# Two graph layers on one core: edges loaded in two parts, weight bounds from ScalarE's sums, steps of row groups set between a tile's products

**Profile.** The page is one execution under the profiler, slowest core; times in us unless marked ns, Lnnn a source line. Parts: engine busy times, 40 slices in busy tenths (PEclk is TensorE's granted clock), DMA queues, the critical chain, the costliest instruction groups (busy, mean ns, idle before and its releaser), DMA issues.

```text
span 1697.1 us, 28307 instructions
## 1 busy us (share of the span) xinstructions
PE 1522.2 (90%) x7956; PEld 809.8 (48%) x7957; DVE 1065.1 (63%) x1940; ACT 434.5 (26%) x839; POOL 577.5 (34%) x1520
## 2 busy tenths in 40 slices
PE   1884899995979899998999999979999999999998
PEld 1341445553545454454545545424554645546445
DVE  6836566435987786777777768269835555455442
ACT  3461545431112222222222222145300202002000
POOL 1121542332656686666767767100000000000000
PEclk9795899997999999999999999999999999999999
DMA  7020243118455665575656666683240332303102
GB/s 270 2 105 19 65 143 59 28 33 165 99 116 123 141 140 137 128 162 133 139 137 135 141 141 146 139 321 102 86 128 7 123 96 73 118 29 110 61 1 73
DMA packets 411407, 185.64 MB, mean 109 GB/s; under 512 B 376803, under 2 KB 393719, under 8 KB 411270
## 3 DMA queue, kind: packets, MB, share of 16 engines
q1 hardware_dynamic: 411270, 184.03, 42.1%
HBM read 76.45 MB, written 77.11 MB: 90 GB/s over the span
## 4 chain that ended last, share of the span: by engine, by line
PE 55%; DVE 14%; issue 8%; SPq 8%; DMA 7%; ACT 2%; DVEq 2%; POOLq 2%; POOL 1%; ACTq 1%
PE pair L1488 20%; PE pair L1543 12%; PE pair L1339 10%; PE pair L1406 7%; SPq L419 5%; PE pair L1351 5%; DMA a_scratch<-area 4%; DVE slots L861 2%; DVE slots L864 2%; DVE slots L865 2%; DVE area L910 1%; DVE slots L859 1%; POOLq L599 1%; SPq L440 1%; DMA wstage<-c_scratch 1%
## 5 line engine op out<-in xcount | busy, mean ns | idle before, releaser
L1406 PE MATMUL pair<-h,area 128*128 128x512 f16 x2400 | 556.1, 386 | 1.8 <-issue 1.4
L1406 PEld LDWEIGHTS pair<-h,area 128*128 128x128 f16 x2400 | 236.3, 99 | 267.2 <-issue 23.4
L1488 PE MATMUL pair<-area,h 128*128 128x500 f16 x1600 | 339.3, 374 | 7.8 <-DVE h L1025 7.8
L1351 PE MATMUL pair<-slots 128*128 128x240 f16 x1632 | 208.6, 275 | 99.4 <-DVE slots L865 66.5
L602 POOL CAST fbuf<-etab 128x12 f16 (+2 forms) x640 | 196.2, 306 | 199.3 <-DVE slots L865 127.5
L1488 PEld LDWEIGHTS pair<-area,h 128*128 128x128 f16 x1600 | 155.3, 97 | 191.0 <-issue 9.6
L1351 PEld LDWEIGHTS pair<-slots 128*128 128x128 f16 x1632 | 159.3, 100 | 161.0 <-DVE slots L865 68.9
L1137 ACT ACTIVATE area<-pair 128x320 f32<-128x320 f32 x160 | 69.9, 437 | 630.6 <-PE pair L1351 455.4
L859 DVE TENSOR_TENSOR slots<-iota_r,fbuf 128x640 f16<-128x640 f16 x200 | 103.4, 517 | 179.2 <-PE pair L1351 119.6
L1543 PE MATMUL pair<-wmat,area 128*125 128x512 f16 x960 | 209.0, 379 | 0.0
L604 POOL TENSOR_TENSOR fbuf<-etab,negbase 128x4 f16 (+3 forms) x640 | 204.5, 320 | 0.5 <-issue 0.2
(11 more groups left out here) (192 smaller groups left out, 1126.2 us busy)
## 6 DMA issues: line engine op xcount, KB each, us to landing
c_scratch<-area SPq DMA_DIRECT2D x160, 160.0 KB, 2.4
a_scratch<-area SPq DMA_DIRECT2D x320, 80.0 KB, 2.2
xt<-x_scratch SPq DMA_DIRECT2D x20, 500.0 KB
out_x<-xt SPq DMA_DIRECT2D x20, 500.0 KB
xt<-in_x SPq DMA_DIRECT2D x19, 512.0 KB, 3.9
x_scratch<-xt SPq DMA_DIRECT2D x19, 512.0 KB, 2.9
wstage<-c_scratch SPq DMA_DIRECT2D x17, 500.0 KB, 4.4
slots<-c_scratch SPq DMA_DIRECT2D x17, 500.0 KB, 4.7
```

Of the source, the lines that this page charges most:

```text
L1351: return pe.matmul(dest, touches[:, t, 0:P], touches[:, t, P:CS], start=first, stop=last, skip_group_check=True)
L1406: last = pe.matmul(sum_pair(e)[:, half * H:(half + 1) * H], wts(e)[:, q, k, :], hpart(k, r)[:, half * H:(half + 1) * H], start=k == q == r ...
L1488: ins = pe.matmul(sums_of(c, f), hpart(k, q)[:, f * P:(f + 1) * P], counts, start=first and q == 0, stop=last and q == 1, skip_group_check ...
```

**Old kernel.**

| | before |
|---|---|
| time, median of 3 | 1696.58 us (1696.31 to 1697.04) |
| profiled execution's own time | 1699.52 us |
| its span | 1697.1 us |
| PE busy | 1522.2 us (90%) |
| DVE / ACT / POOL busy | 1065.1 (63%) / 434.5 (26%) / 577.5 us (34%) |
| chain of waits, whole span | PE 55%, DVE 14%, issue 8%, SPq 8%, DMA 7% |

**Computes.**

```python
edge_index = jnp.stack([src, dst])
h = jnp.maximum(_layernorm(x, axis=-1), 0.0)
support = h @ W0                                     # 2500 x 1024 x 1024
x = x + segment_sum(support[src] * edge_weight[:, None], dst, 2500)
h = jnp.maximum(_layernorm(x, axis=-1), 0.0)
deg = 1 + (how often a node stands in src);  norm = deg[row]**-0.5 * deg[col]**-0.5
h2 = h @ W1.T + b
x = x + segment_sum(norm[:, None] * h2[col], row, 2500)   # edges and self loops
# dst = int(2500 * uniform ** 2), sorted: low rows have by far the most edges
```

**Patch.** It has five parts. (1) Each of the three loads of edges (125 partitions) is cut into one of 112 and one of 13 partitions. (2) The bound of W0 comes from ScalarE's absolute sums, between its copies of the edge fields, and no longer from VectorE's maxima; TensorE spreads the scans to all partitions before it handles this bound. (3) W1 is loaded as soon as W0 is split, and no longer behind the loads of the window ranges; ScalarE doesn't wait for it in a place of its own, and the bound's way through TensorE lies inside support tile 4. VectorE's moments of the fourth group of rows stand ahead of the first quad. (4) The steps of a quad stand between the blocks `k` of the tile's products instead of after them. (5) The first quad has 32, 16, 8 and 8 chunks per window in eight static steps (before: 8 each in four steps).

```diff
-    UH, UP, UL = 8, 4, 2
+    U0, UH, UP, UL = (32, 16, 8, 8), 8, 4, 2
...
-        def chunks_of(n):
-
-            return (UH if n < HQ else UP if n < UQ else UL) if isinstance(n, int) else UL
+        def chunks_of(n, w=0):
+
+            if not isinstance(n, int) or n >= UQ:
+                return UL
+            return U0[w] if n == 0 else UH if n < HQ else UP
...
-            return [(steps_before(n) + i, i * 8 // u, 8 // u) for i in range(u // 2)]
+            if not isinstance(n, int) or n >= UQ:
+                return [(steps_before(n), 0, 4, 0)]
+            parts = [(w, 8 // min(8, chunks_of(n, w)), c) for w in range(4) for c in range(0, chunks_of(n, w), 8)
+                     if chunks_of(n, w) >= 8 or w % (8 // chunks_of(n, w)) == 0]
+            return [(steps_before(n) + i, w, count, c) for i, (w, count, c) in enumerate(parts)]
...
-        MOMENTS_AT = {0: 3, 4: 4, 8: 5}
+        MOMENTS_AT = {4: 4, 8: 5}
...
-            sp.dma_start(w_n, edge_weight.rearrange(e_rows, p=EP)).then_inc(edges_in, 16)
-            sp.dma_start(dst_i, dst.rearrange(e_rows, p=EP)).then_inc(edges_in, 16)
-            sp.dma_start(src_i, src.rearrange(e_rows, p=EP)).then_inc(edges_in, 16)
+            for own, given in ((w_n, edge_weight), (dst_i, dst), (src_i, src)):
+                for at in (slice(0, EP // 16 * 16), slice(EP // 16 * 16, EP)):
+                    sp.dma_start(own[at], given.rearrange(e_rows, p=EP)[at]).then_inc(edges_in, 16)
...
+            sp.wait_ge(w0_lo, KD)
+            sp.dma_start(w_nat, w1.rearrange("(k p) f -> p k f", p=P)).then_inc(w1nat_in, 16)
             sp.wait_ge(ranges_ready, 2)
             for k in range(NB):
                 sp.dma_start(wrow[:, k * 2 * P:(k + 1) * 2 * P],
                              wsmall[:, 2 * k:2 * k + 2]).then_inc(wrow_in, 16)
-
-            sp.wait_ge(w0_lo, KD)
-            sp.dma_start(w_nat, w1.rearrange("(k p) f -> p k f", p=P)).then_inc(w1nat_in, 16)
...
-            dve.wait_ge(edges_in, 48)
+            dve.wait_ge(edges_in, 96)
...
-            parts = top[:, 8:12]
-            for k in range(4):
-                dve.wait_ge(w0nat_in[k], 16)
-                chain(nc.vector.tensor_reduce(parts[:, k:k + 1],
-                                              w_nat[:, k * KD // 4:(k + 1) * KD // 4, :].rearrange("p k f -> p (k f)"),
-                                              AX.X, ALU.max, apply_absolute_value=True))
-            nc.vector.tensor_reduce(top[:, 4:5], parts, AX.X, ALU.max).then_inc(top_ready, 1)
...
+            dve.wait_ge(w0_summed, KD)
+            nc.vector.tensor_reduce(top[:, 4:5], w_sums[:, 0, :], AX.X, ALU.max).then_inc(top_ready, 1)
             dve.wait_ge(top_tp, 2)
-            nc.vector.tensor_reduce(top[0:1, 7:8], bank[0][0:1, 0:P], AX.X, ALU.max).then_inc(top_row, 1)
+            nc.vector.tensor_reduce(top[0:1, 7:8], WO[0:1, 640:640 + P], AX.X, ALU.max).then_inc(top_row, 1)
             dve.wait_ge(top_all, 2)
-            powers(bank[1][:, 0:1], 2, 1)
+            powers(WO[:, 1000:1001], 2, 1)
...
+            moments(3)
+            for t in range(2, STEP0 - 1):
                 sup_left(t)
+            scale_shift(3)
             dve.wait_ge(w1_summed, KD)
-            nc.vector.tensor_reduce(top[:, 3:4], w1_sums[:], AX.X, ALU.max).then_inc(top_ready, 1)
-            dve.wait_ge(top_tp, 3)
-            nc.vector.tensor_reduce(top[0:1, 5:6], bank[0][0:1, 0:P], AX.X, ALU.max).then_inc(top_row, 1)
-            dve.wait_ge(top_all, 3)
-            powers(bank[1][:, 0:1], 0, 1)
-            nc.vector.tensor_scalar(scale_of[:, 0:1], sc[:, 8:9], 2.0 ** 13, None, ALU.mult).then_inc(w_pow, 1)
-
+            nc.vector.tensor_reduce(top[:, 3:4], w_sums[:, 1, :], AX.X, ALU.max).then_inc(top_ready, 1)
...
+                    if isinstance(n, int) and n == 0:
+                        for w in range(4):
+                            further_of(w, chunks_of(0, w))
+                    else:
+                        with dve.Fori(0, 4) as w:
+                            further_of(dve.snap(n * 4 + w, min_val=0, max_val=NW - 1), chunks_of(n))
...
-                sup_left(w + STEP0 - 1)
...
+            hots_of(0)
+            dve.wait_ge(top_tp, 3)
+            nc.vector.tensor_reduce(top[0:1, 5:6], bank[0][0:1, 0:P], AX.X, ALU.max).then_inc(top_row, 1)
+            dve.wait_ge(top_all, 3)
+            powers(bank[1][:, 0:1], 0, 1)
+            nc.vector.tensor_scalar(scale_of[:, 0:1], sc[:, 8:9], 2.0 ** 13, None, ALU.mult).then_inc(w_pow, 1)
             for w in range(PQ):
-                hots_of(w)
                 if w > 0:
+                    hots_of(w, 0, 1)
                     second_part(w - 1, (w - 1) % 2, True)
-                hots_of(w, 2, 4)
+                    hots_of(w, 1, 2)
+                sup_left(w + STEP0 - 1)
+                hots_of(w, 2, 8)
                 support_share(w)
-                further(w, chunks_of(w))
+                further(w)
...
+            def weight_sums(n, k):
+
+                at = agg_t if n == 0 else wstage
+                done = w1_summed if n else w0_summed
+
+                need(act, done, k - 1)
+                act.activation(at[:, k % 2].rearrange("p q f -> p (q f)"), w_nat[:, k, :], ACT.Abs,
+                               accum_out=w_sums[:, n, k:k + 1]).then_inc(done, 1)
             for f in range(F):
+                act.wait_ge(w0nat_in[f], 16)
+                for k in range(f * KD // 4, (f + 1) * KD // 4):
+                    weight_sums(0, k)
...
+            act.wait_ge(w0_summed, KD)
             transposed(0)
             std(1)
             act.wait_ge(w_pow, 1)
@@ -1215,13 +1245,11 @@
                 if t == 1:
                     std(2)
                 if t in (2, 3):
-                    if t == 2:
-                        act.wait_ge(w1nat_in, 16)
+                    act.wait_ge(w1nat_in, 16)
                     for k in range((t - 2) * KD // 2, (t - 1) * KD // 2):
-
-                        need(act, w1_summed, k - 1)
-                        act.activation(wstage[:, k % 2].rearrange("p q f -> p (q f)"), w_nat[:, k, :], ACT.Abs,
-                                       accum_out=w1_sums[:, k:k + 1]).then_inc(w1_summed, 1)
+                        weight_sums(1, k)
+                if t == 3:
+                    std(3)
...
-            def step(n, s, pair, w0, u):
-
-                pe.wait_ge(hots_ready, n + 1)
+            def step(n, this, s, pair):
+
+                st, w0, count, done = this
+                pe.wait_ge(hots_ready, st + 1)
+                u = 8 // count
                 for t in range(8):
                     w = w0 + t // u
-                    last = multiply(hot(s), t, win(pair, w), first=w % 2 == t % u == 0, last=t % u == u - 1)
+                    last = multiply(hot(s), t, win(pair, w), first=w % 2 == t % u == done == 0,
+                                    last=t % u == u - 1 and done + u >= chunks_of(n, w))
                 last.then_inc(step_used, 1)
...
-            spread_max(1, P, 4)
-            to_all(2, bank[1][:, 0:1], 7, 8)
...
+            spread_max(1, P, 4, WO[:, 640:640 + P])
+            to_all(2, WO[:, 1000:1001], 7, 8)
+            pe.wait_ge(w_pow, 1)
+            STEPS_AT = {2: (3, 3), 4: (2, 3, 5, 7), 8: (2, 3, 4, 5, 6, 7, 7, 7)}
             for t in range(T):
+                w = t - STEP0
+                quad = 0 <= w < PQ
                 support(t, 0, 2)
                 if t + 1 < T:
                     transpose_rows(t + 1)
-                support(t, 2, KD)
-                if t == STEP0 - 1:
+                if w == 0:
                     pe.wait_ge(ranges_ready, 2)
                     spread_max(2, P, 3)
-                    to_all(3, bank[1][:, 0:1], 5, 6)
-                    pe.wait_ge(table_ready, 1)
-                    pe.wait_ge(w_pow, 2)
-                w = t - STEP0
-                if 0 <= w < PQ:
-                    need(pe, win_evac, w)
-                    steps(w, WIN)
+                for k in range(2, KD):
+                    support(t, k, k + 1)
+                    if w == 0 and k == 2:
+                        to_all(3, bank[1][:, 0:1], 5, 6)
+                        pe.wait_ge(table_ready, 1)
+                        pe.wait_ge(w_pow, 2)
+                    if quad:
+                        all_steps = steps_of(w)
+                        for i, at in enumerate(STEPS_AT[len(all_steps)]):
+                            if at == k:
+                                if i == 0:
+                                    need(pe, win_evac, w)
+                                step(w, all_steps[i], all_steps[i][0] % 2, WIN)
+                if quad:
                     further(w, WIN)
```

More of the change, by code:

```diff
@@ L319, in out_pair @@
             return WIN if m % 2 == 0 else WO
[L321 to L323 removed]
+        def chunks_of(n, w=0):
+            if not isinstance(n, int) or n >= UQ:
+                return UL
+            return U0[w] if n == 0 else UH if n < HQ else UP
         def steps_before(n):
```

(81 more changed lines are left out.)

12 lines of the change are left out of this document (6 added, 6 removed).

**Outcome.** Change in run time: -3.2%.

| | before | changed |
|---|---|---|
| time, median of 4 | 1696.81 us (1696.31 to 1699.05) | 1644.79 us (1642.53 to 1646.96) |
| profiled execution's own time, its span | 1699.52, 1697.1 us | 1643.00, 1641.3 us |
| PE busy | 1522.2 us (90%) | 1507.0 us (92%) |
| DVE / ACT / POOL busy | 1065.1 / 434.5 / 577.5 us | 1064.6 / 443.1 / 596.6 us |

The ratio of the times is 0.9682 (95% interval 0.9665 to 0.97): 3.2% faster; between the medians of the table it is 52.0 us or 3.1%.

The account below looks back on a forecast made before the run. The prediction took TensorE's waits in the first 240 of 1697 us as what the change acts on. Gains of 7.5 + 26 + 16 + 1.3 less 4.6 made 46 us, so about 1650 us, range 1640 to 1667.

Parts of the forecast that it names:

- the forecast of no change: Behind the first 240 of 1697 us, TensorE's work runs on and should only shift.
- Start: forecast 7.5 us: Ahead of the first support: earlier edges and the removal of VectorE's W0 maxima together gain 7.5 us.
- some 7 us earlier: At the start: smaller loads bring the edges some 7 us earlier, estimated from VectorE's 8.90 us wait.
- little: Before the first support: little of the 9.24 us of W0's maxima returns; ScalarE's sums and the scans' spreading precede the scale.
- Tile 4: forecast 26 us: End of tile 3 to tile 5: about 30 us instead of 56, minus 26.
- The stall of 3 us for W1's bound: Inside tile 4: about 3 us of stall stays, since VectorE builds two steps ahead of the scale.
- six of seven batches turned into steps: First quad: six of seven batches become four steps; batches were read as most of the 50.7 us to tile 5.
- One batch was expected to stay: First quad: one batch, of a window that keeps its 8 chunks, should remain.
- Tiles 5 to 7: forecast 16 us: Tiles 5 to 7: VectorE works beside products; about 16 us each, 48 instead of 64.3, minus 16.
- Tile 8: forecast -1.7 us: Tile 8: starts 1.3 us quicker, but late rows for the later moments may cost VectorE 3 us.
- Last tile: forecast -1.6 us: Last quad: its supports end behind its steps, costing another 1.6 us.
- The strongest other side: ScalarE and VectorE hold TensorE 4 us or more in each of sixteen tiles, half clock stays: 1701 us; chance of slower 0.02.

**Why the prediction was right, and where its steps missed.**

The forecast was 1650 us, in a range of 1640 to 1667, from a sum of 46 us; measured were 1644.8 us, 52.0 us less than 1696.8. Up to the start of the aggregation the sum was close: 46 against 47.7 us in the traces. In part that was luck: the terms were off by up to 4 us each, both ways, and the largest was given to the wrong cause. Behind it the forecast of no change missed by 8.1 us in the profiled pair and by 4.3 by the medians.

**The main cause.** TensorE waited in the first 240 of 1697 us for work that other engines did one after the other, and the change put most of that work beside products or ahead of them. Two parts make most of it. Each was put back alone in the changed kernel with its counts loaded one by one, which takes 1648.1 us and starts the aggregation at 346.71 us. With the steps of a quad put back behind the tile's last product alone, the aggregation starts 16.7 us later and the time rises by 19.4 us. With W1's load put back behind the window ranges alone, it starts 15.0 us later and the time rises by 12.3 us. With the edges loaded whole again it is 9.8 us, with W0's maxima back on VectorE 5.1, with the first quad back in four steps 3.9. All five together bring it 45 to 48 us forward. The order in which VectorE makes the moments also changed and wasn't put back alone.

**Start: forecast 7.5 us, measured 11.1 at the first support.** Both terms were too small. The edges were expected some 7 us earlier and landed 8.2 us earlier (9.43 us after the span's start, where it was 17.66), and all of that reached the first support. Of the 9.24 us of VectorE's maxima "little" was to be saved, 0.5 by the sum; it was 2.8 us: from the landing of the edges to the first support 35.1 us instead of 37.9, and 2.8 us were lost when the maxima alone were put back on VectorE. The mechanism is as forecast: ScalarE's last sum of W0 and its last copy of the fields end at 34.8 us, and the spreading of the scans, 4.33 us, stands behind them. Another 2.6 us that the sum didn't hold were gained in tiles 0 to 3.

**Tile 4: forecast 26 us, measured 23.1, and for another reason than given.** From the end of tile 3 to tile 5 it was 55.9 us before and 32.8 after (the forecast said about 30). The stall of 3 us for W1's bound isn't there: idle behind the bound's product is 0.86 us, since VectorE had built its two steps by 97.2 us and TensorE came to the bound's product only at 98.0. What the forecast named as the larger part, six of seven batches turned into steps, is the smaller one: with the batches back and everything else as changed, tile 5 starts only 3.5 us later. The forecast read the 50.7 us from the bound to tile 5 as mostly batches; they are 18.0 of them (143.43 to 161.42 us), and 17.6 when put back. What made them look like more was the 9.66 us of idle ahead of them. VectorE's timeline of the kernel before has 5.2 us of moments there and then 2.49 us on the way to the first batch:

```profile
133.44 4.83 DVE L681 BATCH_NORM_STATS2 stats<-h 128x6 f32<-128x512 f32 x8
...
141.42 0.18 DVE L886 CAST fbuf<-etab 128x24 f16 x1 [2.49 <-issue]
```

The larger part is the early load of W1: without it tile 5 starts 13.4 us later, as ScalarE, which works in order, stands 12.74 us for W1 and is then late for the rows of tile 4 as well. In the kernel before it stood for W1 like this:

```profile
96.92 1.06 ACT L1223 ACTIVATE wstage<-h 128x1024 f16<-128x1024 f32 x1 [7.79 <-DMA h<-in_L_gnn_W]
```

The place of the steps gives 6.9 us at the start of tile 5, again more than the batches. One batch was expected to stay, and it did; from the end of the last step to tile 5 it takes 6.5 us.

**Tiles 5 to 7: forecast 16 us, measured 13.6.** They take 50.7 us, 16.9 each, where 16 were forecast. The cause is as forecast: with the steps behind the last product again they take 63.7 us (51.2 with them between the products). Tiles 5 and 7 are as forecast or better (16.0 and 14.6 us); tile 6 takes 20.1, as one of its steps waits 3.75 us for VectorE. VectorE's timeline of the changed kernel there, and behind it GpSimd's:

```profile
148.75 0.95 DVE L863 TENSOR_TENSOR slots<-iota_r,fbuf 128x640 f16<-128x640 f16 x1
149.63 2.61 DVE L865 TENSOR_TENSOR slots<-iota_r,fbuf 128x1024 f16<-128x1024 f16 x1
152.16 1.44 DVE L868 TENSOR_TENSOR slots<-slots,fbuf 128x640 f16<-128x640 f16 x1
153.52 1.44 DVE L869 TENSOR_TENSOR slots<-slots,fbuf 128x640 f16<-128x640 f16 x1
154.88 0.48 DVE L863 TENSOR_TENSOR slots<-iota_r,fbuf 128x640 f16<-128x640 f16 x1
```

```profile
149.31 2.38 POOL L591 TENSOR_TENSOR agg_s<-h,agg_s 128x1024 f16<-128x1024 f32 x1
151.66 2.95 POOL L636 TENSOR_TENSOR wstage<-h,wstage 128x512 f16<-128x512 f32 x2
```

While GpSimd subtracts halves (149.31 to 154.61 us), the four operations of one step take 6.1 us (148.75 to 154.88); elsewhere they take 1.8. The forecast had counted about 16 us a tile without this. The Trainium skill ("SBUF — State Buffer", section "SBUF: two separate sides") says that a VectorE instruction with two SBUF inputs and a GpSimd one that reads SBUF lock each other out for a whole instruction; the durations here agree with that: the operation that starts at 149.63 us, 0.68 us long elsewhere, ends 0.55 us after GpSimd's first subtraction.

**Tile 8: forecast -1.7 us (1.3 gained, 3 lost), measured -3.7; that something would be lost was right, its reason wrong.** The gain of 1.3 us is there (the tile's first 12 products take 2.75 us instead of 4.06), so the loss is 5.0 us. Late rows were to hold VectorE. They didn't: its moments start at 187.01 us, with no wait for a transfer. What was late is GpSimd, which gathers the fields of a step and stands behind the second halves of W1 in program order. VectorE's and GpSimd's timelines of the changed kernel:

```profile
179.14 0.49 DVE L863 TENSOR_TENSOR slots<-iota_r,fbuf 128x640 f16<-128x640 f16 x1 [4.95 <-POOL fbuf L613]
...
183.05 2.40 DVE L868 TENSOR_TENSOR slots<-slots,fbuf 128x640 f16<-128x640 f16 x1
```

```profile
176.34 1.16 POOL L636 TENSOR_TENSOR wstage<-h,wstage 128x512 f16<-128x512 f32 x1 [0.41 <-ACT wstage L1174]
177.56 0.95 POOL L640 MEMSET h<- 128x1024 f32 x1
178.45 0.21 POOL L611 CAST fbuf<-etab 128x24 f16 x1
```

GpSimd has the first fields ready at 179.1 us, 4.95 us after VectorE had stopped for them; the second step is then slowed once more beside GpSimd (2.40 us for one operation that takes 0.48 elsewhere), and TensorE waits 3.41 us in the middle of the tile. With the steps behind the last product the same tile takes 14.25 us. So the wait comes with the new place: a step asked for in mid-tile has less slack for what stands ahead of it.

**Last tile: forecast -1.6 us, measured +1.1.** The support ends behind the steps now, as forecast, and no time is lost by it. The quad's sums have been copied out by then. Before, ScalarE copied them first (381.18 to 382.28 us) and only then took the support; after the change it takes the support at once, at 334.47 us, 0.04 us after the products' end.

**The aggregation: forecast no change, measured 8.1 us in the profiled pair.** That TensorE's work behind the first 240 us "runs on and should only shift" is the step of the forecast that didn't hold in the traces. The same instructions take 1305.25 us before and 1297.15 after. In its loop the kernel before has, now and then, a wait behind which TensorE runs at half clock, 1.2 GHz. PE's timeline of the kernel before and of the changed one, each at a long wait:

```profile
661.61 1.56 PE L1351 MATMUL pair<-slots 128*128 128x240 f16 x8 [2.35 <-DVE slots L865]
662.96 2.34 PE L1406 MATMUL pair<-h,area 128*128 128x512 f16 x5
```

```profile
611.83 0.99 PE L1379 MATMUL pair<-slots 128*128 128x240 f16 x8 [1.80 <-DVE slots L869]
612.69 2.55 PE L1433 MATMUL pair<-h,area 128*128 128x512 f16 x11
```

Behind 2.35 us of idle five products take 2.34 us, 0.47 each; behind 1.80 us eleven take 2.55, 0.23 each. The granted clock was 0.97 of 2.4 GHz over 540 us of the loop before and 0.99 after (in the 10 us behind the wait of the first pair 0.83), and the mean of the loop's products fell from 386 to 382 ns, which over 2400 of them is 9.6 us (their busy time fell by 8.0, from 556.1 to 548.1). But it isn't shown that the change causes this, nor that the clock is all of it: with the edges whole these products are busy for 552.3 us, and the aggregation is longest. In eight profiled kernels with the same work in the aggregation, one execution each, it took 1296.3 to 1305.8 us: 1305.8 with the edges whole, 1304.6 with the first quad short, 1296.3 with W0's maxima on VectorE. The executions of one kernel differ by about as much: seven of the kernel before, timed beside these, lie between 1694.0 and 1701.6 us, four of the kernel with the steps behind the last product between 1658.5 and 1672.7. The kernel before lies at one end and the changed one near the other. So the 8.1 us can be chance of the executions that were profiled, and why one falls on one side and another on the other stays open. The Trainium skill ("TensorE: Matmul & The Clock Gate", "Part 1: The HAM clock gate") says that the chip judges the activity over windows that run free and are not started anew with the kernel. That would let the same wait cost a drop in one execution and none in another; no run here tests it.

The strongest other side, ScalarE and VectorE holding TensorE by 4 us or more in each of sixteen tiles, isn't seen: tiles 9 to 18 take 12.89 us each in both kernels, and of tiles 5 to 19 only 6 and 8 have a wait of TensorE inside, 3.75 and 3.41 us. The 1701 us put on that outcome isn't added up in the forecast; sixteen times 4 us on top of 1650 would be 1714.

**What to carry to other kernels.**

Where one engine builds pieces for TensorE in a few buffers, put their use between the other products and not behind them: the pieces beyond the buffers are then built while TensorE works, and the next tile's first 12 products ran at full clock, in 2.75 us instead of 4.1 to 4.4 (16.7 us in all here). A wait far down an engine's program order can be set by a transfer that was merely issued late behind another one's condition (15.0 us here), so look at the issue times of the queue and not at the landing alone. Before a loop is replaced because its rounds look dear, take off what stands ahead of them: in the kernel before the batches were 18.0 of the 27.7 us between the last step and the next tile (the rest was VectorE's other work and its way to the first batch), and their replacement, with one batch left over, gave 3.5 at the start of tile 5.

**What the runs showed of the hardware that wasn't expected.**

- A load of 125 partitions in one transfer moved with what was queued behind it at about 260 GB/s; as 112 and 13 partitions the queue was at about 400, and three such loads landed 8.2 us earlier. From 9.4 to 17 us the DMA engines were busy all the time in both (shares of 1.02 to 1.05); with 125 partitions the packets took longer.
- One batch in a loop behind nested run-time conditions costs far more than its work. In the changed kernel VectorE spends 2.78 us of "issue" on its way to it, TensorE idles 4.11 us ahead of it, 1.7 of them after VectorE has finished, and 1.36 us behind it, while batches in a row come every 2.36 us.
- The same 1300 us of code differed by up to 9.5 us between profiled executions of kernels that only start it at another time (1305.8 with the edges whole, 1296.3 with W0's maxima on VectorE), which is as much as some of the parts tested here are worth. The start of that code in the trace told the parts apart where the whole time did not.
